# First-layer expert weights: DMA from the biased copy for all 71 tiles instead of for the first 16

**Profiler page.** The page is one execution under the profiler, slowest core; times in us unless marked ns, Lnnn a source line. Parts: engine busy times, 40 slices in busy tenths (PEclk is TensorE's granted clock), DMA queues, the critical chain, the costliest instruction groups (busy, mean ns, idle before and its releaser), DMA issues.

```text
span 347.3 us, 8771 instructions
## 1 busy us (share of the span) xinstructions
PE 317.3 (91%) x2494; PEld 298.4 (86%) x2494; DVE 247.2 (71%) x898; ACT 196.6 (57%) x518; POOL 180.2 (52%) x192
## 2 busy tenths in 40 slices
PE   7899999989998989999999999669999999999940
PEld 6757899978988779899999899669999999999930
DVE  5988898997887977899867576414544456988643
ACT  2456644466434464444647656436766768888731
POOL 5023004142038657177764657777897777555440
PEclk9999999999999999999999999969999999999995
DMA  7489000004201001016540666453313238756513
GB/s 196 123 251 296 2 0 3 0 3 171 75 1 34 31 0 56 11 46 172 146 108 17 163 155 177 148 121 83 96 27 84 85 81 221 223 153 193 159 45 116
DMA packets 40622, 35.34 MB, mean 102 GB/s; under 512 B 9232, under 2 KB 33040, under 8 KB 40576
## 3 DMA queue, kind: packets, MB, share of 16 engines
q1 hardware_dynamic: 35200, 25.59, 27.5%
q0 software_dynamic: 4320, 8.92, 7.6%
q10 hardware_dynamic: 1056, 0.26, 0.3%
HBM read 20.64 MB, written 14.12 MB: 100 GB/s over the span
## 4 chain that ended last, share of the span: by engine, by line
PE 69%; DVE 15%; DMA 4%; issue 4%; SPq 3%; POOL 2%; ACT 1%; ACTq 0%; POOLq 0%; DVEq 0%
PE ps_s L1301 17%; PE ps_t L1318 16%; PE ps_o L1228 11%; PE ps_t L1242 6%; PE ps_s L1136 3%; PE ps_s L1138 3%; PE ps_s L1137 3%; PE ps_s L1285 2%; DVE nmax L978 2%; DVE h_f L801 2%; DVE h L748 2%; PE ps_m L1189 1%; PE ps_m L1214 1%; DMA xs<-slots 1%; DMA pT<-pairs 1%
## 5 line engine op out<-in xcount | busy, mean ns | idle before, releaser
L590 POOL DMA_INDIRECT pairs<-pT,dst_i x71 | 70.2, 988 | 32.8 <-DVE pT L1077 18.8
L567 POOL DMA_INDIRECT slots<-h,slot_i x64 | 62.6, 978 | 34.0 <-issue 17.9
L698 ACT ACTIVATE probs<-ps_s,w_t 128x128 f32<-128x128 f32 x220 | 62.9, 369 | 27.8 <-DVE w_t L1047 15.8
L1318 PE MATMUL ps_t<-w_sb,probs 128*128 x568 | 76.0, 277 | 0.7 <-ACT probs L698 0.5
L1318 PEld LDWEIGHTS ps_t<-w_sb,probs 128*128 128x128 f32 x568 | 69.9, 194 | 1.1 <-issue 1.1
L1228 PE MATMUL ps_o<-v_sb,pT 128*128 128x128 f32 x512 | 62.6, 276 | 1.5 <-DVE x_sb L846 0.9
L1228 PEld LDWEIGHTS ps_o<-v_sb,pT 128*128 128x128 f32 x512 | 60.5, 192 | 3.9 <-DVE x_sb L846 1.7
L1301 PE MATMUL ps_s<-xT,w_t 128*128 128x128 f32 x440 | 59.0, 278 | 0.0
L662 ACT ACTIVATE probs<-ps_s,nmax 128x1024 f32<-128x1024 f32 x32 | 35.6, 1113 | 34.3 <-DVE nmax L978 34.3
L1301 PEld LDWEIGHTS ps_s<-xT,w_t 128*128 128x128 f32 x440 | 54.3, 194 | 0.0
L1077 DVE TENSOR_TENSOR pT<-ps_t,b_bc 128x128 f32<-128x128 f32 x71 | 20.7, 291 | 45.6 <-PE ps_t L1318 36.5
(11 more groups left out here) (181 smaller groups left out, 467.9 us busy)
## 6 DMA issues: line engine op xcount, KB each, us to landing
xs<-slots SPq DMA_DIRECT2D x71, 65.0 KB, 2.1
qk<-w_biased SPq DMA_DIRECT2D x16, 258.0 KB, 3.3
pT<-pairs SPq DMA_DIRECT2D x8, 512.0 KB, 4.2
w_biased<-w_sb SPq DMA_DIRECT2D x1, 2064.0 KB, 7.3
w_sb<-in_L_ffn_w_dram SPq DMA_DIRECT2D x1, 2048.0 KB, 14.6
out_dram<-x_sb SPq DMA_DIRECT2D x8, 256.0 KB
x_sb<-in_L_attn_x_dram SPq DMA_DIRECT2D x3, 512.0 KB, 3.7
pairs<-pT,dst_i POOLq DMA_INDIRECT x71
```

Of the source, the lines that this page charges most:

```text
L567: nc.gpsimd.indirect_dma_start(out=slots_dram, out_offset=bass.IndirectOffsetOnAxis(ap=slot_i[:, k, first + t:first + t + 1], axis=0), in_ ...
L590: nc.gpsimd.indirect_dma_start(out=y_dram, out_offset=bass.IndirectOffsetOnAxis(ap=dst_i[:, u, 0:1], axis=0), in_=y_sb[:, u], in_offset=No ...
L698: ins = nc.scalar.activation(gT[:, t % 2, j * P:(j + 1) * P], ps_h(t)[:, j * P:(j + 1) * P], ACT.Gelu_apprx_tanh, bias=w1_of(t)[:, HID + j ...
L1318: ins = nc.tensor.matmul(ps_y(t - 1), gT[:, (t - 1) % 2, j * P:(j + 1) * P], w[:, bass.ds(at + j * D, D)], start=(j == 0), stop=(j == HB - 1))
```

**Starting point.**

- median of 3 runs: 351.21 us (350.27 to 352.41)
- profiled execution, its own time: 349.14 us
- its span in the trace: 347.3 us
- granted TensorE clock, mean: 0.976
- TensorE matmuls, busy: 317.3 us (91%)
- VectorE, busy: 247.2 us (71%)
- ScalarE, busy: 196.6 us (57%)
- GpSimd, busy: 180.2 us (52%)
- DMA moved: 35.34 MB, mean 102 GB/s

**Computes.**

```python
mod = (silu(c) @ wmod).reshape(4, 6, 1, -1)          # sa, ca, ga, sb, cb, gb
h = layernorm(x) * (1 + ca) + sa
x = x + ga * attention(h, Wq, bq, Wk, bk, Wv, bv)     # one head, D = 128
h = layernorm(x) * (1 + cb) + sb
probs = softmax(h @ w_router)                         # 8 experts
topk_w, topk_idx = top_k(probs, 2)
# for each row and its two experts e, weighted by topk_w:
#   gelu(h @ w1[e] + b1[e]) @ w2[e] + b2[e]           # 128 -> 512 -> 128
x = x + gb * (weighted sum over the two experts)
```

**Change tried.** All 71 tiles get their weights by DMA, so the copy on VectorE is never made. The address of the expert in the DRAM copy no longer comes from `tile_i` but from the tile's row in `slots`, divided by the size of an expert's region; SyncE reads that row register once and uses it for both transfers of the tile. Steps 1 to 64 now issue a load of w1 six tiles ahead, after waiting for the gelu that frees its buffer.

```diff
-W1_DMA, W1_BUF = 16, 7
+W1_DMA, W1_BUF = ALL_TILES, 7
...
+            rows = {}
+
+            def load_row(t):
+                return sp.value_load(row_i[0:1, t:t + 1], min_val=0, max_val=NSLOT - P)
+
             def load_w1(t):
...
                 if t >= W1_BUF:
                     sp.wait_ge(s("gelu_ready"), t - W1_BUF + 1)
-                row = load_expert(sp, t)
-                sp.dma_start(w1_early[:, t % W1_BUF], w1_dram[bass.ds(row * P, P)]).then_inc(s(f"w1_in_{t % W1_BUF}"), 16)
+                if t not in rows:
+                    rows[t] = load_row(t)
+                sp.dma_start(w1_early[:, t % W1_BUF], w1_dram[bass.ds(rows[t] // REGION * P, P)]).then_inc(s(f"w1_in_{t % W1_BUF}"), 16)
...
-                row = sp.value_load(row_i[0:1, t:t + 1], min_val=0, max_val=NSLOT - P)
+                if t not in rows:
+                    rows[t] = load_row(t)
+                row = rows[t]
                 sp.dma_start(xs[:, t % NBUF], slots_dram[bass.ds(row, P)]).then_inc(s(f"x_in_{t % NBUF}"), 16)
...
                 if what == "tile" and 1 <= n and n + W1_BUF - 1 < W1_DMA:
                     load_w1(n + W1_BUF - 1)
+                    rows.pop(n + W1_BUF - 1)
```

**Outcome.** Run time went up by 1.5%.

The changed kernel takes 356.66 us (median; 353.48 to 359.74), the kernel before 350.35 us (349.25 to 352.48): a ratio of 1.0154, with an interval from 1.0116 to 1.0193. The ratio leaves out the slowest of the eight runs of the changed kernel, a slow execution of 359.74 us, so the loss is 5.4 us by the ratio and 6.3 by the medians. The changed kernel is slower by 1.5%, and its time lies above the range of the prediction.

The account below looks back on a forecast made before the run. The prediction took TensorE to set the pace through the expert tiles, with one large hole of 5.63 us caused by SyncE. Its sum was 351.2 - 4 - 0.8 + 1.2, about 347.6 us, between 343 and 356.

Parts of the forecast that it names:

- VectorE is not the limit; taking its copies away brings nothing: Expert tiles: TensorE sets the pace, so removing 55 VectorE copies of 0.43 us each brings nothing there.
- Sharing the register read lets the blanks start 4 to 5 us earlier, and the hole shrinks by 4: SyncE before the blanks: nine steps fall from 2.3 to about 1.6 us each, shrinking TensorE's 5.63 us wait by about 4.
- that gate: At the blanks: VectorE's dst_ready, expected to hold the blanks once they can start 4 to 5 us earlier.
- the terms of 4 and 0.8 us in the sum: Savings: 4 us from TensorE's shorter hole, 0.8 from the slow pieces behind it (given as 0.5 to 1).
- The DMA queues will be nearly full, and buffers six tiles ahead absorb it; 1 to 1.5 us: From 250 us: 55 more 258 KB loads add 136 GB/s; buffers absorb most, leaving a cost of 1 to 1.5 us.
- the term for everything was 1.2: The 1.2 us added in the sum for the extra weight loads' DMA traffic, allowed as 1 to 1.5 us.
- The way to the other side: Rival at SyncE: address arithmetic fills the 0.8 us between issues, stalling TensorE, about 357 us; slower by over 0.5%: 0.27.

**Why the prediction was wrong.**

**The main cause.** The change made every expert tile depend on SyncE, which issues one thing after another, and in the last third it has more to issue than the tiles leave time for. Reading the row register, issuing the rows and issuing the weights takes 1.74 us a tile, 1.87 with some longer issues among them. That is under TensorE's 1.90. But from 286.06 to 317.96 us, with five loads of pairs and two stores between 14 tiles, it became 2.28 us a tile. The lead of the loads, the time by which weights are issued ahead of their product, ran out near tile 60, and TensorE lost 4.1 us from there to its last product. What shows it: with the loads of pairs and stores issued by ScalarE and every byte still moved, TensorE had no late wait for weights, at a DMA share of 0.97 and 306 GB/s in the window from 300 to 325 us. There all 71 loads cost 1.3 us over copying the weights of tiles 16 to 70 on VectorE (353.02 against 351.73), where in SyncE's order they cost 6.3 (356.66 against 350.35; 5.4 by the ratio of 1.0154).

**"VectorE is not the limit; taking its copies away brings nothing": right.** It is busy for 22.6 us less, and no product of TensorE came earlier for it.

**"Sharing the register read lets the blanks start 4 to 5 us earlier, and the hole shrinks by 4": wrong.** The hole is the pause in which TensorE waits for the rows of tile 19, behind the writes of blank rows in SyncE's order: 5.63 us before, 7.14 after. The steps ahead of the blanks did become shorter, from 2.3 to 1.74 us. But SyncE was then held by the destination rows of tiles 9 to 11, which VectorE makes between other routing work. They were finished at 212.44 us before and at 213.95 after, in two executions that already stood 1.3 us apart in attention. I had named that gate and not looked up its time. With the shared read alone the kernel took 349.97 us against 350.05, with the blanks 0.6 us earlier and 1.4 us longer. So the terms of 4 and 0.8 us in the sum measured nothing. A saving ahead of a wait is worth no more than the distance to what the wait stands for.

**"The DMA queues will be nearly full, and buffers six tiles ahead absorb it; 1 to 1.5 us": the traffic was about right, the term was not.** The share was 0.78, 0.87 and 0.97 in the three windows from 250 to 325 us, where I had worked out 0.74, 1.04 and 1.07. The late stage cost 4 to 5 us, and the term for everything was 1.2: with DMA only up to tile 42 the kernel took 351.35 us, about 1.3 above the kernel before, and the rest of the loss is late, 4.1 us in the trace. What I had left out of the sum was SyncE's own time. I had its price per step, and never added the loads of pairs and the stores to it.

**How far bytes matter.** With loads of a quarter of the size from tile 16 on, and the same issues, the kernel took 354.13 us, 4.1 above the 350.05 measured beside it. SyncE still needed 2.25 us a tile once pairs came, and TensorE took 28.8 us from tile 60 to its last product, against 29.2 with full loads and 25.1 before. So the late loss hardly depends on the bytes of the weights. The issues of 0.8 to 1.5 us instead of 0.33 do not come from them either: such issues stand in the trace with quarter loads (0.79 us at a DMA share of 0.41) and in the kernel before (1.62 us, a load of pairs at a share of 0.59). What sets them is open. Bytes may lengthen single waits: the last loads of weights, issued behind 512 KB of pairs, landed 6.2 us after their issue.

**The way to the other side was close in time and half right in cause.** It said 357 us by a step of 1.9 us or more for two transfers, with the lead lost at the blanks never won back. The step was 1.74 to 1.87 us and held TensorE's pace until the pairs came. It won back little: weights were issued 7.8 us ahead of their product at tile 33 and 8.2 at tile 49. But the lead lost at the blanks was not needed for the loss. With DMA only for tiles 0 to 15 and 51 to 70, where nothing is added around the hole, the kernel still took 353.24 us, 3.2 above the 350.05 beside it, and issued the weights of tile 51 no further ahead (7.1 us, 7.4 in the changed kernel). So the stretch with the pairs is enough. That the forecast of this rival, 357 us, came so near is partly luck.

**What a reader of the profile could have seen before.** The page does not count issuing DMAs as busy, so SyncE has no share there. Its timeline before the change has it: 1.15 us from issue to issue at 0.34 each. One such read and two issues is, as an estimate from these, some 1.6 us of 1.9. The loads of pairs and stores that come on top are slices of 0.38 to 1.62 us, with reads and waits around them; two of them:

```profile
299.95 0.46 SPq L453 DMA_DIRECT2D out_dram<-x_sb  x1
...
303.20 1.62 SPq L448 DMA_DIRECT2D pT<-pairs  x1
```

The Trainium skill, in "Perfetto Trace Analysis", section "What 'DMA-bound' means", lists as one kind of bound the sequencer that issues, its track solid with DMA slices. This case has that bound with a track that is not solid: in a step of 1.74 us the two DMA slices fill 0.66, register reads and arithmetic 0.52 (0.27, 0.15 and 0.10), and short gaps and moves the rest. In "DMA: Bandwidth & Descriptors", section "Issuing engines are not separate DMA queues", the Trainium skill says that DMAs of all engines run on the same 16 and that issuing from several saves only the time to initiate, "usually small relative to the DMA itself". Both agree with the traces: the move to ScalarE left the share at 0.97, and an issue, 0.58 or 1.16 us, is shorter than the 2.1 and 3.3 us that rows and weights took to land before the change. But these transfers overlapped each other while the issues stood one after another, and so the smaller time decided here.

**What stays open.** The move to ScalarE took both the instructions off SyncE and 512 KB pieces out from ahead of the weights in its queue, and placed them two to four steps later; no run separates these. That SyncE kept 2.25 us a tile with quarter loads of weights speaks for the instructions. The cost around the hole, about 1.3 us, has an interval that touches zero. From tile 18 to 21 the traces took 15.2 to 15.7 us in the three kernels with full-size extra loads there, 13.7 with quarter loads and 12.7 to 14.6 in the four without extra loads, so bytes are a likely cause of it; that is argued from one execution of each.

**What to carry to other kernels.**

Moving work from an engine with room to a DMA moves it to the sequencer that issues the DMA: add up, per tile, register reads, issues, stores and waits on that sequencer, in the busiest stretch, and compare the sum with the pace of the engine it feeds. Here a step that fitted with a tenth to spare (1.74 us of 1.90) no longer did once seven more transfers were issued among 14 tiles. And when a saving stands ahead of a wait, look up when the thing waited for is ready before counting it.

**What was not expected of the hardware.**

- The two DMA slices of a step are 0.33 us each, but the register load from SBUF (0.27 us), the arithmetic on it (0.15 us) and the gaps around them put rows 1.16 us behind the issue before; weights with the register at hand follow in 0.58 us.
- With pairs and stores on ScalarE the DMA engines delivered 306 GB/s over 25 us at a share of 0.97 with no late wait of TensorE for weights. Full queues alone did not stall the kernel.
- Single issues on SyncE took 0.8 to 1.6 us instead of 0.33 to 0.39, at DMA shares of 0.41, 0.59 and 0.78 to 0.97 in their windows, and with loads of 64 KB as with 258 KB.
- Eight writes of blanks took 8.12 us to issue in one trace and 9.54 us in the trace with the shared register read alone, where their number and size are the same, and the two kernels' times did not differ.
